# Four stack buffers, dummy matmuls in two stretches, and a moved normalisation in a three-stage kernel

### Which function is being tuned?

```python
x = x + window_attention(group_norm(x))      # 8x8 windows, shifted by 4; 12 heads of 8;
                                             # cosine scores + 16*sigmoid(position bias) + mask
t = tokens(x)                                # 16 x 256 tokens of 96
t = t + row_attention(layer_norm(t))         # 64 rows of 64 tokens; 6 heads of 16;
                                             # causal, at most 16 back; gate; projection
t = t + experts(layer_norm(t))               # 4 experts, hidden 384, gelu, best 2 of 4:
                                             # softmax gates, kept two renormalised
```

### What was edited?

The second attention gets four stacks, chosen by image parity and unit, and waits for the transfer of two images before. ScalarE copies the key halves of both units of the next image in the first half of a step. A bfloat16 tile of ones is multiplied into PSUM places that nobody reads, 55 times in the setup and the first steps and 17 times in the second seam, always 512 columns. VectorE normalises chunk 0 of the experts one step later, and chunk 1 is normalised by GpSimd in two operations. The transposition of the first gates and its copy come one step later in the first chunk.

```diff
+STACK_BUFFERS = (2, 4)
-        "stacks": [sb(f"stack{k}_{L}", [P, 2 * heads, slot], F16) for k in range(2)],
+        "stacks": [sb(f"stack{k}_{L}", [P, 2 * heads, slot], F16) for k in range(STACK_BUFFERS[layer])],
...
+    def tensor_warm(pe, count, to=score_banks[0][:, 1, :]):
+        for _ in range(count):
+            pe.matmul(to, warm_tile[:], warm_tile[:, 0:1].to_broadcast(list(to.shape)), start=True, stop=True)
+    def tensor_warm_start(pe):
+        pe.wait_ge(warm_set, 1)
+        tensor_warm(pe, 14)
-    def tensor_images(pe, images):
+    def tensor_images(pe, images, keep_warm=0):
         for b in images:
+            tensor_warm(pe, keep_warm)
...
     def vector_program(v):
+        v.memset(warm_tile[:], 1.0).then_inc(warm_set, 1)
...
         if k == 0:
-            act_stacks(act, n + 2, b + 1, 0)
-            act_value_half(act, b + 1, ahead, 0, 0)
+            act_stacks(act, n + 2, b + 1, 0, odd_ahead)
+            act_stacks(act, n + 3, b + 1, 1, odd_ahead)
             act_copy_probs(act, n - 1, 1)
             act_exp(act, n, k)
-            act_value_half(act, b + 1, ahead, 0, 1)
+            act_values(act, b + 1, ahead, 0)
         else:
             act_values(act, b + 1, ahead, 1)
-            act_stacks(act, n + 2, b + 1, 1)
...
-            at_least(pool, transposed[k], 16 * b)
-            here, stack = qk[:, k], stacks[k]
+            at_least(pool, transposed[2 * odd + k], moved(b - 2, odd))
+            here, stack = qk[:, k], stacks[2 * odd + k]
...
             steps(pool, a1["pool"], N - 4, N)
+            pool.wait_ge(qm["xn_ready"], 1)
+            moe["pool_normalise"](pool, 1)
             moe["pool"](pool)
...
             norm_root(v, s, qm, 0)
+            steps(v, a1["dve"], N - 3, N - 2)
             moe["normalise"](v, 0)
-            steps(v, a1["dve"], N - 3, N - 2)
-            moe["normalise"](v, 1)
             steps(v, a1["dve"], N - 2, N - 1)
...
         def _(pe):
+            setup["pe_warm_start"](pe)
             setup["pe"](pe)
             setup["pe_images"](pe, range(0, 2))
             setup["pe_table"](pe)
-            setup["pe_images"](pe, range(2, 9))
+            setup["pe_warm"](pe, 2)
+            setup["pe_images"](pe, range(2, 9), 1)
             setup["pe_group"](pe, 0)
-            setup["pe_images"](pe, range(9, 12))
+            setup["pe_images"](pe, range(9, 12), 1)
+            setup["pe_warm"](pe, 3)
...
-            setup["pe_images"](pe, range(12, B))
-            a0["pe_first_image"](pe, setup["pe_group"])
-            window_steps(pe, a0["pe"], 2, 4)
+            setup["pe_images"](pe, range(12, B), 1)
+            setup["pe_warm"](pe, 6)
+            a0["pe_first_image"](pe, setup["pe_group"], setup["pe_warm"])
+            a0["pe"](pe, 1, 0, 1, lambda: setup["pe_warm"](pe, 7, bank[2]))
+            window_steps(pe, a0["pe"], 3, 4)
...
-            steps(pe, a1["pe"], N - 4, N - 2)
+            steps(pe, a1["pe"], N - 4, N - 3)
+            a1["pe"](pe, B - 2, 1, (B - 2) % 6, lambda: warm_project_bank(pe, setup["pe_warm"], 6, bank[2], q1["x_ready"]))
...
             moe["pe_inputs"](pe, 0)
-            steps(pe, a1["pe"], N - 2, N)
+            a1["pe"](pe, B - 1, 0, (B - 1) % 6, lambda: setup["pe_warm"](pe, 2, unread))
+            setup["pe_warm"](pe, 2, unread)
+            a1["pe"](pe, B - 1, 1, (B - 1) % 6, lambda: setup["pe_warm"](pe, 3, unread))
+            setup["pe_warm"](pe, 2, unread)
             a1["pe_output_project"](pe, B - 2)
             a1["pe_probs_transpose"](pe, N - 1, 1)
+            setup["pe_warm"](pe, 2, unread)
             moe["pe_inputs"](pe, 1)
...
-            if is_chunk(c, 0) and m == 3:
+            if is_chunk(c, 0) and m == 4:
                 pe_gates_T(pe, 0)
...
                 if m == 1:
                     dve_select(v, 0)
                     dve_renormalise(v, 0)
+                if m == 2:
                     dve_gates_T(v, 0)
```

More of the change, by code:

```diff
@@ L107, in build @@
         xT_all = sb("xT_all", [C, B, T])
+        warm_tile = sb("warm_tile", [P, P], BF16)
         gn_scale = sb("gn_scale", [C, B])
@@ L174 @@
 SET_BEFORE = [0, 1 + 3 * VALUE_BUFFERS[0]]
-SET_ONCE = 6 + 3 * sum(VALUE_BUFFERS)
+SET_ONCE = 4 + STACK_BUFFERS[1] + 3 * sum(VALUE_BUFFERS)
 def set_once_pool(pool, nc, bufs, layer, done):
@@ L182, in set_once_pool @@
     vals = bufs["vals"]
-    start, memsets = SET_BEFORE[layer], 1 + 2 * layer
+    start, memsets = SET_BEFORE[layer], 1 + STACK_BUFFERS[1] * layer
     if layer == 1:
@@ L267, in loads_and_tables @@
     half_set = sem("half_set")
+    warm_set, warm_tile = sem("warm_set"), s["warm_tile"]
     set_once, group_loaded, w_qkv1_loaded, w_proj1_loaded = (sem("set_once"), sem("group_loaded"),
@@ L563, in weights_ready @@
         pe.wait_ge(weights_loaded, 16 * 2)
-    return {"act_images": scalar_images, "act_group": scalar_group, "act_logit": scalar_logit,
+    return {"pe_warm": tensor_warm, "pe_warm_start": tensor_warm_start, "act_images": scalar_images, "act_group": scalar_group, "act_logit": scalar_logit,
             "pe_images": tensor_images, "pe_table": tensor_table, "pe_group": tensor_group, "pe_weight_sums": tensor_weight_sums,
@@ L765, in pe_output_project, with pe_step @@
             last.then_inc(q["proj_out_ready"], 1)
-    def pe_step(pe, b, k, third):
+    def pe_step(pe, b, k, third, before_project=None):
         n = 2 * b + k
@@ L771, in pe_step @@
         pe_probs_transpose(pe, n - 1, 1 - k)
+        if before_project is not None:
+            before_project()
         if k == 0:
@@ L971, in pool_step, with pe_first_image @@
                                     ALU.subtract).then_inc(q["stack_ready"], 1)
-    def pe_first_image(pe, group_sums):
+    def pe_first_image(pe, group_sums, warm):
         pe_project(pe, 1)
@@ L978, in pe_first_image @@
         group_sums(pe, 1)
+        warm(pe, 5)
         pe_first_row_groups(pe, 0, 0, 0)
         pe_second_row_groups(pe, 0, 0)
+        warm(pe, 4, score_banks[1][:, 1, :])
         pe_shift(pe, 0, 0)
@@ L1109, in seam_act @@
     a0["act_copy_probs"](act, 29, 1)
-    a1["act_stacks"](act, 0, 0, 0)
+    a1["act_stacks"](act, 0, 0, 0, 0)
     a1["act_values"](act, 0, 0, 0)
@@ L1113, in seam_act @@
     a0["act_exp"](act, 30, 0)
-    a1["act_stacks"](act, 1, 0, 1)
+    a1["act_stacks"](act, 1, 0, 1, 0)
     a0["act_copy_probs"](act, 30, 0)
@@ L1118, in seam_act @@
     a0["act_exp"](act, 31, 1)
-    a1["act_stacks"](act, 2, 1, 0)
+    a1["act_stacks"](act, 2, 1, 0, 1)
     a0["act_copy_probs"](act, 31, 1)
@@ L1125, in seam_act @@
     a1["act_values"](act, 1, 1, 1)
-    a1["act_stacks"](act, 3, 1, 1)
+    a1["act_stacks"](act, 3, 1, 1, 1)
     a1["act_copy_probs"](act, 0, 0)
@@ L1178, in seam_pool @@
 def seam_pool(pool, a1):
-    a1["pool_stack"](pool, 0, 0, 0)
-    a1["pool_stack"](pool, 1, 0, 1)
+    a1["pool_stack"](pool, 0, 0, 0, 0)
+    a1["pool_stack"](pool, 1, 0, 1, 0)
     pool.wait_ge(a1["q"]["ln_newton_step"], 3)
@@ L1217, in row_attention @@
     q = {n: sem(n + "1") for n in names}
-    transposed = [sem(f"row_stack_transposed{k}") for k in range(2)]
+    transposed = [sem(f"row_stack_transposed{i}") for i in range(STACK_BUFFERS[1])]
     def unit(n):
@@ L1224, in image, with moved @@
         return not isinstance(b, int) or 0 <= b < B
+    def moved(b, odd):
+        return 8 * b + 16 - 8 * odd
     def pe_inputs(pe, b, to=loop_inputs):
@@ L1252, in sp_stacks @@
         at_least(sp, q["scores_ready"], 2 * b - 2)
-        sp.dma_start_transpose(to, stacks[k][:].rearrange("p h e -> p (h e)")).then_inc(transposed[k], 16)
+        i = 2 * (b % 2) + k
+        sp.dma_start_transpose(to, stacks[i][:].rearrange("p h e -> p (h e)")).then_inc(transposed[i], 16)
     def pe_scores(pe, n, b, k, odd):
         if unit(n):
-            at_least(pe, transposed[k], 16 * (b + 1))
+            at_least(pe, transposed[2 * odd + k], moved(b, odd))
             at_least(pe, q["probsT_copied"], n - 1)
@@ L1315, in pe_probs_transpose, with pe_step @@
             last.then_inc(q["probsT_ready"], 1)
-    def pe_step(pe, b, k, turn):
+    def pe_step(pe, b, k, turn, warm=None):
         n = 2 * b + k
         pe_scores(pe, n, b, k, turn % 2)
+        if warm is not None:
+            warm()
         pe_probs_transpose(pe, n - 1, 1 - k)
@@ L1363, in act_copy_probs, with act_stacks @@
                                  score_banks[k][:, 0, 0:TILES3 * P], ACT.Copy).then_inc(q["probsT_copied"], 1)
-    def act_stacks(act, n, b, k):
+    def act_stacks(act, n, b, k, odd):
         if unit(n):
             at_least(act, q["qk_ready"], b + 1)
-            at_least(act, transposed[k], 16 * b)
-            nc.scalar.activation(stacks[k][:, heads:, 0:2 * d].rearrange("p h (e d) -> p h e d", d=d),
+            at_least(act, transposed[2 * odd + k], moved(b - 2, odd))
+            nc.scalar.activation(stacks[2 * odd + k][:, heads:, 0:2 * d].rearrange("p h (e d) -> p h e d", d=d),
```

(34 more changed lines are left out.)

### What did one profiled run look like?

One profiled execution on the slowest core, in us unless ns is written; L12 is line 12 of the kernel. 1 busy time (PEld: TensorE's weight loads), 2 busy tenths in 40 slices (PEclk: granted clock), 3 DMA queues, 4 the chain that ended last, 5 costly groups with the idle time before them and its releaser, 6 DMA issues.

```text
span 408.0 us, 14593 instructions
## 1 busy us (share of the span) xinstructions
PE 364.9 (89%) x5454; PEld 265.0 (65%) x5454; DVE 303.1 (74%) x748; ACT 278.7 (68%) x647; POOL 140.3 (34%) x330
## 2 busy tenths in 40 slices
PE   3766999999999887899899988899899999999995
PEld 1434666667666565577677766688567777777773
DVE  1886788888888965677677886767788777777775
ACT  1465767677676654677778766777767777777772
POOL 8024243634536333556666552980200000000000
PEclk9998699999999999899999989999999999999999
DMA  7126233232222233365533330420023032030300
GB/s 217 34 55 149 43 61 60 49 61 46 59 58 48 58 47 47 40 82 81 74 69 72 77 60 2 99 59 0 21 83 96 2 97 75 24 96 0 96 19 19
DMA packets 58988, 24.85 MB, mean 61 GB/s; under 512 B 53299, under 2 KB 57801, under 8 KB 58182
## 3 DMA queue, kind: packets, MB, share of 16 engines
q1 hardware_dynamic: 58586, 24.19, 29.0%
q0 software_dynamic: 96, 0.07, 0.2%
q10 hardware_dynamic: 268, 0.08, 0.1%
HBM read 10.06 MB, written 1.68 MB: 29 GB/s over the span
## 4 chain that ended last, share of the span: by engine, by line
PE 61%; DVE 17%; DMA 8%; ACT 6%; issue 6%; POOL 2%; ACTq 0%; POOLq 0%; DVEq 0%
DMA qkT<-stack 5%; PE score_banks L1841 5%; PE image_banks L669 5%; PE score_banks L1838 5%; PE score_banks L1839 4%; PE score_banks L728 4%; DVE negmax L859 3%; PE score_banks L1827 3%; PE score_banks L1828 3%; PE score_banks L1829 3%; PE image_banks L1242 3%; PE bank L746 2%; PE score_banks L695 2%; PE bank L763 2%; PE score_banks L1314 2%
## 5 line engine op out<-in xcount | busy, mean ns | idle before, releaser
L1992 DVE TENSOR_TENSOR hidden_lo<-hidden,hidden_hi 128x512 fp32r<-128x512 f32 x96 | 65.6, 685 | 20.6 <-ACT hidden_hi L1896 20.5
L1894 ACT ACTIVATE hidden<-score_banks 128x512 f32<-128x512 f32 x64 | 38.3, 599 | 23.0 <-PE score_banks L1829 17.2
L963 POOL TENSOR_TENSOR stack<-qk,ones 128x192 f16<-128x192 f32 x32 | 16.5, 514 | 71.5 <-DVE qk L900 70.9
L1838 PE MATMUL score_banks<-hidden_hi,w_hi 128*96 128x512 f32 x96 | 38.5, 401 | 1.5 <-ACT hidden_hi L1896 1.5
L1841 PE MATMUL score_banks<-hidden_lo,w_hi 128*96 128x512 f32 x96 | 38.5, 401 | 1.2 <-DVE hidden_lo L1992 1.1
L1896 ACT ACTIVATE hidden_hi<-score_banks 128x512 fp32r<-128x512 f32 x64 | 38.0, 594 | 0.0
L1839 PE MATMUL score_banks<-hidden_hi,w_lo 128*96 128x512 f32 x96 | 38.0, 395 | 0.0
L859 DVE TENSOR_REDUCE negmax<-score_banks 128x12 bf16<-128x768 f32 x32 | 30.4, 951 | 2.4 <-PE score_banks L695 1.7
L815 ACT ACTIVATE probsT<-score_banks 128x384 f32<-128x384 f32 x32 | 15.7, 491 | 23.9 <-PE score_banks L728 23.9
L728 PE MATMUL score_banks<-perm,probs 128*128 128x128 f32 x192 | 29.2, 291 | 0.0
L1894 ACT ACTIVATE hidden<-bank 128x512 f32<-128x512 f32 x32 | 19.1, 598 | 13.5 <-PE bank L1829 11.8
(11 more groups left out here) (214 smaller groups left out, 964.2 us busy)
## 6 DMA issues: line engine op xcount, KB each, us to landing
xT_all<-gate_scratch SPq DMA_DIRECT2D x8, 768.0 KB, 5.2
x_all<-in_x SPq DMA_DIRECT2D x4, 384.0 KB, 8.8
out<-moe_final SPq DMA_DIRECT2D x8, 192.0 KB, 2.0
qkT<-stack SPq DMA_TRANSPOSE x64, 2.7
w<-in_w SPq DMA_DIRECT2D x1, 579.0 KB
w<-in_w SPq DMA_DIRECT2D x1, 576.0 KB, 6.5
w_qkv<-in_w_qkv SPq DMA_DIRECT2D x2, 144.0 KB, 7.0
perm<-in_permutations SPq DMA_DIRECT2D x1, 256.0 KB, 2.8
```

Of the source, the lines that this page charges most:

```text
L1838: pe.matmul(y, w2_hi[:, m, :], hidden_hi[m % HBUF][:], start=(i == 0), stop=False)
L1894: nc.scalar.activation(hidden[m % 2][:], h_bank[m % HBUF], ACT.Gelu)
L1992: v.tensor_tensor(hidden_lo[m % HBUF][:], hidden[m % 2][:], hidden_hi[m % HBUF][:], ALU.subtract).then_inc(q["hidden_lo"], 1)
```

### How long did it take before?

| | |
|---|---|
| time, median of 3 runs | 412.16 us (408.87 to 413.58) |
| the profiled execution | 409.86 us, its span 408.0 us |
| TensorE busy | 364.9 us (89%) |
| VectorE busy | 303.1 us (74%) |
| ScalarE busy | 278.7 us (68%) |
| GpSimd busy | 140.3 us (34%) |
| chain that ended last | PE 61%, DVE 17%, DMA 8%, ACT 6%, issue 6% |
| granted TensorE clock, mean | 0.978 of full speed |

### Did it help?

The kernel now needs 0.94% more time.

| | before | after |
|---|---|---|
| time, median (range) | 410.95 us (408.52 to 414.63, 20 runs) | 415.81 us (411.62 to 419.68, 20 runs) |
| ratio after / before | | 1.0094, 95% interval 1.0069 to 1.012 |
| span of the profiled execution | 408.0 us | 416.2 us |
| TensorE busy | 364.9 us (89%) | 378.4 us (91%) |
| VectorE / ScalarE / GpSimd busy | 303.1 / 278.7 / 140.3 us | 303.0 / 276.0 / 141.6 us |

The change makes the kernel slower by 0.9%; the ratio and its interval count the fast runs of each kernel alone. The profiled execution of the changed kernel took 418.01 us, near the top of its runs, so 8.2 us between the spans is more than the change costs.

The account below looks back on a forecast made before the run. TensorE was taken as the engine nearly everything passes through, bounding the experts too. Gains of 2 (setup) + 1 + 1.3 + 1.3 (seam) + 0.7 (stacks) = 6.3 us gave 406 us, range 401.5 to 411.

Parts of the forecast that it names:

- Setup: Kernel start, 20 to 60 us: 55 dummies keep TensorE's clock up, 3 us back less 1 us overrun, net 2 us.
- Second seam: Seam into the experts: 1 us of clock back; shorter waits for attention output and gates, 1.3 us each.
- Four stacks: Second attention: transposes hold TensorE up 1.0 us in all; four buffers bring about 0.7 us, steady period unchanged.
- opposite case: Clock falls, dummies delay setup 5 us, ScalarE's copy costs 0.2 us in 14 images: 417 us; over 1% slower, chance 0.08.

### Why was the prediction wrong?

The prediction was 406 us, faster; the kernel became slower, 415.81 against 410.95 us, ratio 1.0094. **The main cause is a term that the prediction didn't have: the 55 setup dummies lengthen TensorE's list by 110 instructions, and this moves the moments at which the blocks of the program (16,384 bytes each, on DMA queue 8) are fetched into the transfers that the second attention waits for.** The kernel before with 55 matmuls of 8 columns added in the wait for the first load took 416.75 us in place of 411.85 us (ratio 1.0119, 1.0079 to 1.0159), at nearly the same mean clock (0.962 against 0.965). From the projection of image 4 to that of image 15 in the second attention it needed 62.98 us in place of 59.15, and TensorE's wait there for the transfers from stack to `qkT` rose from 1.0 to 3.8 us. With the setup dummies cut so that they add 256 instructions, about a whole block, and with ScalarE's old order, the same stretch took 59.32 us.

ScalarE's new order is the second cause. In this stretch, where the changed kernel took 63.45 us, the traces with and without each of them put 1.7 to 2.2 us on the order and 2.1 to 3.3 us on the dummies. Undoing one of the two does not bring the time back: with ScalarE's old order the changed kernel took 412.56 us, without its dummies 413.27 us, and the kernel before beside them 410.88 us. How the 4.9 us between the medians divide is not settled: the moved normalisation and gates were not run by themselves, and the kernel before with four stacks and the new order took 411.13 us, where the same with the moved normalisation and gates (the changed kernel without dummies) took the 413.27 us, with intervals that overlap.

The Trainium skill, page "Runtime: NRT & Kernel Launch", section "Instruction fetch mechanics", says that an engine's instructions are refilled in 16 KiB blocks of 256 over a DMA queue of the sequencer, and that crossing a block's border is mostly hidden. The traces agree with the blocks: packets of 16,384 bytes, one for each image of 255 TensorE instructions, and none in the loop's second turn. They also qualify "hidden": what TensorE is shown waiting for is a transfer beside them, which took 4.3 us to land where 2.7 is usual.

The steps of the prediction, one by one:

- **Setup, net 2 us gained by a higher clock: failed.** The dummies did raise the clock: in the first 60 us, 10.2 us at the lower level became 6.8 us. But the first projection came only 0.5 us sooner, and from it to the last projection of the first attention the kernel took 111.92 us, before 111.91. The clock saved where it was low before, from 40 us on, and was lost earlier, and dummies themselves got onto the path. This chain of the changed kernel (start, length, what) shows six of them in a row (`L407`), at the lower clock, ahead of the projection (`L684`):

```profile
24.50 0.43 PE score_banks L407
24.93 0.43 PE score_banks L425 x2
25.36 2.56 PE score_banks L407 x6
27.92 1.94 PE image_banks L684 x4
```

  The prediction charged 1 us for dummies that run past their event; these six alone are 2.56 us, and one dummy was 0.43 us here and not the 0.23 us it used.

- **Second seam, 1 + 1.3 + 1.3 us gained: the waits went, the time did not.** TensorE's wait for the attention output, 1.9 us, vanished and that for the gates fell from 1.8 to 0.2 us, as forecast. Yet from the projection of image 15 to the second transposition of gates it took 64.88 us, before 63.80. The transfer of the first (even) of image 15's two units and dummies took the place of the waits on the chain:

```profile
243.36 4.94 DMA qkT<-stack
...
248.84 0.54 PE image_banks L407 x2
...
250.69 0.54 PE image_banks L407 x2
...
251.55 0.76 PE image_banks L407 x3
...
253.62 0.54 PE image_banks L407 x2
...
254.90 0.43 PE image_banks L407 x2
```

  That is 2.8 us of dummies on the path. The transfer, with a block of the program in it, took 4.94 us where it took 2.7 in the kernel before and was done 2.2 us ahead of its use. And the low clock was not removed but came later, when TensorE had no slack left: the experts' matmuls of 512 columns, 0.23 us apart before, started 0.43 us apart at 262 us of the changed kernel, and the second seam has 6.8 us at the lower level where it had 3.4. With the dummies taken out again the changed kernel needed 63.80 us, the same as before the change, with that transfer back at 2.7 us; its 3.4 us at the lower level came at 262.6 us, again among the experts' matmuls.

- **Four stacks, 0.7 us gained, "the steady period is TensorE's own and stays": failed.** It rose from 5.34 to 5.55 us. ScalarE's new order, which came with the stacks, puts four value copies in a row ahead of the projection, 2.2 us over eleven images (61.38 us with nothing but four stacks and that order added to the kernel before). The 0.2 us an image stood in the prediction's opposite case, but put down to the key copy; the runs moved the key copy and the value copies together. In the measured time of that kernel it doesn't show: 411.13 us, ratio 1.000 (0.9964 to 1.0036), with seams that were 2.3 us shorter in its trace. Whether the four stacks shorten the seams, or the clock happened to stay up, is open. What the buffers give by themselves is open too: with ScalarE's old order and the dummies, four stacks took 61.73 us from image 4 to 15 and 412.56 us in all, two took 62.49 and 414.83 us, with intervals that overlap.

- **The opposite case, 417 us, came close in its number mostly by luck.** Its three parts were a clock that falls all the same, a setup that ends 5 us late and 0.2 us an image from ScalarE. Only the last came out in this form; the setup ended 0.5 us early, and the clock fell in other places. Its sum, 412.2 + 5 + 2.8, gives 417 only if the 3.3 us for the waits and the stacks are still gained.

A lower clock is the strongest rival for the cause of the loss, and the changed kernel's trace does have 10.2 us at the lower level in the first seam, where the kernel before has 3.4; that stretch took 2.5 us longer. It goes with the spread of the changed kernel's own runs: at a mean clock of 0.989 and more they took 411.6 to 413.7 us, at 0.967 and less 418.0 to 419.7. It doesn't explain the difference of the medians: the changed kernel with two stacks and ScalarE's old order ran at a mean clock of 0.981 and took 414.83 us, while the kernel before ran at 0.966 beside it and took 410.88 us.

### What carries over to other kernels?

An added instruction can cost more than its time: it shifts everything behind it against the borders of the program's blocks, and a block may then arrive during a transfer that is waited for. Here 55 tiny matmuls in a wait cost 4.9 us. When a stretch that was not touched becomes slower, look for instruction packets inside its transfers, and try the old code with as many idle instructions added before trusting any other story. A dummy put in a wait is free only if the wait is longer than the dummy at the lower clock (0.43 us here, not 0.23), and a wait removed from a chain is worth only what does not move into its place.

### What did the runs show of the hardware?

- In the eight traces the 131 transfers from stack to `qkT` of the second attention with no block of the program beside them landed 2.7 to 2.8 us after the issue. Where a block of 16,384 bytes on queue 8 began 0.4 to 2.2 us after the issue, and no other block came, they landed after 3.1 to 4.4 us, though the block's own packet took only 0.9 to 1.6 us.
- A loop of six images, about 1,530 TensorE instructions, was fetched once: in its second turn no block came in any trace, and all eight kernels ran that turn at a fixed 5.34 or 5.55 us an image. The Trainium skill, page "Runtime: NRT & Kernel Launch", section "Instruction fetch mechanics", gives TensorE room for 2,048 instructions, which agrees.
- The granted clock in the setup followed the dummies (10.2 us at the lower level in four traces without dummies of 512 columns, 3.4 to 6.8 us in three with them), but the time from the first to the last projection of the first attention hardly did: 111.7 to 112.7 us without, 110.5 to 112.1 us with. As many columns in 128 dummies of 220 left 13.7 us at the lower level, and 114.80 us.
